# Time mixing: rows mixed ahead of one product with plain weights, and another order of the work

### What is the reference?

```python
x = x + _L1_attn_ref(_layernorm(x, axis=-1), Wk, Wv, Wr, Wo, tm_k, tm_v, tm_r, ...)
...
xs = jnp.pad(x, ((0, 0), (1, 0), (0, 0)))[:, :-1, :]     # the row before
xk = x * tm_k + xs * (1.0 - tm_k)                        # so too xv, xr
k = jnp.einsum('btd,ed->bte', xk, Wk)                    # so too v
r = jax.nn.sigmoid(jnp.einsum('btd,ed->bte', xr, Wr))
wkv = _wkv(time_decay, time_first, k, v)                 # recurrence over the rows
ln = layernorm(wkv) * ln_g + ln_b
return jnp.einsum('btd,ed->bte', r * ln, Wo)
```

### Which lines change?

The mixed rows are now made before the product. Each mixture x * tm + xs * (1 - tm) is taken as tm * (x - xs) + xs. `differ` makes x - xs, transposed, with two constant matrices on TensorE in the bank of the transpose; ScalarE scales it by tm (`scale`) and GpSimd adds the transposed previous row (`blend`). The product then has half the matmuls, with the loaded weights; `w_mixed` and its preparation are gone. Products come in the order k, v, r. The first gathered output is weighed and added by VectorE in one operation. x enters the bank of `shift` through an identity product, and ScalarE copies the bank to x. The product `e2v` moves on GpSimd from `clamp` to `divide`. `scores` is split into `tops` and `falls`, and several steps stand elsewhere in the list.

```diff
--- before.py
+++ after.py
@@ -1322,9 +1322,14 @@
                 pool.indirect_dma_start(k.y_dram, bass.IndirectOffsetOnAxis(ap=k.slot_of[:, done:done + 1], axis=0),
                                         yout[:, done % YB, :], None).then_inc(scattered[done % YB], 16)
             if r and t == SCATTER_LAG:
+                pool.memset(r.less_last[:], 0.0).then_inc(r_edges, 1)
+                pool.affine_select(out=r.less_prior[:], in_=m.ident[:], compare_op=ALU.not_equal, fill=-1.0, base=1,
+                                   pattern=[[-1, P]], channel_multiplier=1)
                 pool.memset(r.cen_other[:], -1.0 / D)
                 pool.memset(r.mean_of[:], 1.0 / D).then_inc(r_edges, 1)
-                pool.wait_ge(r_edges, 1)
+                pool.wait_ge(r_edges, 2)
+                pool.affine_select(out=r.less_last[:], in_=r.less_last[:], compare_op=ALU.not_equal, fill=-1.0, base=1 - P,
+                                   pattern=[[-P, P]], channel_multiplier=1)
                 pool.tensor_tensor(r.cen_same[:], m.ident[:], r.mean_of[:], ALU.subtract)
         for z in range(YB):
             pool.wait_ge(scattered[z], 16 * ((NTL - z + YB - 1) // YB))
@@ -1495,19 +1500,12 @@
                 if n == 0:
                     dve.wait_ge(r_loaded, 16 * 11)
                     dve.wait_ge(decay_grown, 1)
-                    dve.tensor_scalar(r.tm_less[:], r.tm[:], -1.0, 1.0, ALU.mult, ALU.add).then_inc(sign_done, 1)
                     dve.tensor_scalar(r.gain[:], r.gain[:], 0.5, None, ALU.mult).then_inc(sign_done, 1)
                     dve.tensor_scalar(r.shift[:], r.shift[:], 0.5, None, ALU.mult).then_inc(sign_done, 1)
                     dve.tensor_scalar(r.grown[:], r.grown[:], -1.0, None, ALU.mult)
-                elif 1 <= n <= 3 * KB:
-                    kind, kb = (n - 1) // KB, (n - 1) % KB
-                    dve.wait_ge(sign_done, 3)
-                    dve.tensor_scalar(r.w_mixed[:, kind, 0, kb, :], r.w_stage[:, kind, kb, :], r.tm[:, kind, kb:kb + 1], None,
-                                      ALU.mult)
-                    dve.tensor_scalar(r.w_mixed[:, kind, 1, kb, :], r.w_stage[:, kind, kb, :], r.tm_less[:, kind, kb:kb + 1], None,
-                                      ALU.mult)
-                elif 3 * KB < n <= 4 * KB:
-                    eb = n - 1 - 3 * KB
+                elif 1 <= n <= KB:
+                    eb = n - 1
+                    dve.wait_ge(sign_done, 2)
                     dve.tensor_scalar(r.wo_gain[:, eb, :], r.w_stage[:, 3, eb, :], r.gain[:, eb:eb + 1], None, ALU.mult)
                     dve.tensor_scalar(r.wo_shift[:, eb, :], r.w_stage[:, 3, eb, :], r.shift[:, eb:eb + 1], None, ALU.mult)
...
@@ -1587,7 +1586,8 @@
     y_at = lambda b: slice(b % YB * S, b % YB * S + S)
     ve_in, less_mean, neg_mean = sb("ve_in", [P, NT]), sb("less_mean", [P, NT]), sb("neg_mean", [P, NT])
     xn = sb("xn", [P, S, D])
-    xt = sb("xt", [P, 2, KB, T + 1])
+    xt, mixed = sb("xt", [P, 2, KB, T + 1]), sb("mixed", [P, 3, KB, T])
+    bias_stage = sb("bias_stage", [2, v.experts, D])
 
     kt, ku, vs = sb("kt", [P, 2, EB, T + 1]), sb("ku", [P, EB, T]), sb("vs", [P, EB, T])
     th, s1 = sb("th", [P, EB, T]), sb("s1", [P, 2, EB, T])
...
@@ -1615,6 +1615,10 @@
         def front(b):
             w.turn(b)
             w.take_x(b)
+
+        def mix(b, kind):
+            w.scale(b, kind)
+            w.blend(b, kind)
 
         w.weigh(0)
         w.gather_up(0)
@@ -1625,6 +1629,9 @@
         w.stats(1)
         w.norm(0)
         front(0)
+        w.differ(0)
+        for kind in range(3):
+            mix(0, kind)
         w.weigh(2)
         w.root(1)
         w.norm(1)
@@ -1636,21 +1643,34 @@
                 front(b + 1)
             if b > 0:
                 w.centre(b - 1)
-            w.scores(b)
+            w.tops(b)
+            if b + 1 < B:
+                w.differ(b + 1)
             if b > 0:
                 w.square(b - 1)
-            w.grow(b)
-            if b + 2 < B:
-                w.root(b + 2)
-            w.gap(b)
-            if b > 0:
                 w.gate(b - 1)
                 w.shift(b - 1)
+            if b + 1 < B:
+                mix(b + 1, 0)
+            w.falls(b)
+            if b + 1 < B:
+                w.scale(b + 1, 1)
+            w.grow(b)
+            w.gap(b)
             w.clamp(b)
+            if b + 1 < B:
+                w.blend(b + 1, 1)
+                mix(b + 1, 2)
             if b > 0:
                 w.add_shift(b - 1)
                 w.project(b - 1)
                 w.deviate(b - 1)
+            if b > 0 and b + 2 < B:
+                w.stats(b + 2)
+            if b + 2 < B:
+                w.root(b + 2)
+            if b > 1:
+                w.level(b - 2)
             if b + 2 < B:
                 w.norm(b + 2)
             if b + 3 < B:
@@ -1663,12 +1683,8 @@
             w.divide(b)
             if b + 3 < B:
                 w.gather_up(b + 3)
-            if b > 1:
-                w.level(b - 2)
             if b > 0:
                 w.add(b - 1)
-            if b + 3 < B:
-                w.stats(b + 3)
         for step in (w.centre, w.square, w.gate, w.shift, w.add_shift, w.project, w.deviate, w.vary):
             step(B - 1)
         w.level(B - 2)
...
@@ -1734,7 +1753,7 @@
         class PE(Work):
             def turn(self, b):
                 pe.wait_ge(done["xn_ready"], b + 1)
-                at_least(pe, done["xt_ready"], b)
+                at_least(pe, done["scaled_r"], b)
                 for kb in range(KB):
                     for s in range(S):
                         last = pe.transpose(bank(0)[:, (kb * S + s) * P:(kb * S + s + 1) * P],
@@ -1742,16 +1761,26 @@
                 last.then_inc(done["xt_in_psum"], 1)
 
             def products(self, b):
-                pe.wait_ge(done["xt_ready"], b + 1)
-                for kind, free, made in ((2, "th_done", "r_done"), (0, "ku_ready", "k_done"), (1, "v_ready", "v_done")):
+                for kind, here_now, free, made in ((0, "mixed_k", "ku_ready", "k_done"), (1, "mixed_v", "v_ready", "v_done"),
+                                                   (2, "mixed_r", "th_done", "r_done")):
+                    pe.wait_ge(done[here_now], b + 1)
                     at_least(pe, done[free], b)
                     for eb in range(EB):
-                        for j in range(2 * KB):
+                        for kb in range(KB):
                             last = pe.matmul(bank(1 + kind)[:, eb * T:(eb + 1) * T],
-                                             r.w_mixed[:, kind, j // KB, j % KB, eb * P:(eb + 1) * P],
-                                             xt[:, b % 2, j % KB, 1 - j // KB:T + 1 - j // KB],
-                                             start=(j == 0), stop=(j == 2 * KB - 1))
+                                             r.w_stage[:, kind, kb, eb * P:(eb + 1) * P], mixed[:, kind, kb, :],
+                                             start=(kb == 0), stop=(kb == KB - 1))
                     last.then_inc(done[made], 1)
+
+            def differ(self, b):
+                pe.wait_ge(done["xt_ready"], b + 1)
+                for kb in range(KB):
+                    for s in range(S):
+                        to = bank(0)[:, (kb * S + s) * P:(kb * S + s + 1) * P]
+                        last = pe.matmul(to, xn[:, s, kb * P:(kb + 1) * P], r.less_prior[:], start=True, stop=(s == 0))
+                        if s > 0:
+                            last = pe.matmul(to, xn[:, s - 1, kb * P:(kb + 1) * P], r.less_last[:], start=False, stop=True)
+                last.then_inc(done["turned"], 1)
 
             def centre(self, b):
                 pe.wait_ge(done["wkv_done"], b + 1)
@@ -1767,9 +1796,11 @@
                 pe.wait_ge(done["s1_done"], b + 1)
                 at_least(pe, done["shift_added"], b)
                 for s in range(S):
+                    to = bank(7)[:, s * D:(s + 1) * D]
+                    pe.matmul(to, m.ident[:], m.x_res[:, S * b + s, :], start=True, stop=False)
                     for eb in range(EB):
-                        last = pe.matmul(bank(7)[:, s * D:(s + 1) * D], s1[:, b % 2, eb, s * P:(s + 1) * P],
-                                         r.wo_shift[:, eb, :], start=(eb == 0), stop=(eb == EB - 1))
+                        last = pe.matmul(to, s1[:, b % 2, eb, s * P:(s + 1) * P], r.wo_shift[:, eb, :],
+                                         start=False, stop=(eb == EB - 1))
                 last.then_inc(done["shifted"], 1)
 
             def project(self, b):
@@ -1797,16 +1828,15 @@
     def _(act):
         class Act(Work):
             def weigh(self, b):
-                for c, made in ((0, "first_weighed"), (1, "second_weighed")):
-                    act.wait_ge(here[c][b], 16)
-                    for s in range(S):
-                        y_t = y[:, c, b % YB * S + s, :]
```

(89 more changed lines are left out.)

### What did one profiled run look like?

One profiled execution on the slowest core, in us unless ns is written; L12 is line 12 of the kernel. 1 busy time (PEld: TensorE's weight loads), 2 busy tenths in 40 slices (PEclk: granted clock), 3 DMA queues, 4 the chain that ended last, 5 costly groups with the idle time before them and its releaser, 6 DMA issues. The chain is left out here.

```text
span 777.8 us, 13632 instructions
## 1 busy us (share of the span) xinstructions
PE 661.0 (85%) x4281; PEld 546.8 (70%) x4281; DVE 536.1 (69%) x1087; ACT 344.5 (44%) x731; POOL 342.4 (44%) x320
## 2 busy tenths in 40 slices
PE   4889999859998999999993789999956729999960
PEld 3556665439896888888883678888855727888850
DVE  4678888956574555544441478999895776888856
ACT  1567777725411333333333465554422713545530
POOL 6877876000031333333224355666441016777630
PEclk9799999976997999999998799999986558999995
DMA  6700000011010311111103941000002102333319
GB/s 225 276 1 2 2 2 1 2 51 61 1 35 28 102 56 56 55 55 56 42 28 116 362 161 40 1 1 1 0 1 69 41 7 89 102 97 102 90 60 312
DMA packets 37184, 54.22 MB, mean 70 GB/s; under 512 B 6644, under 2 KB 28918, under 8 KB 36982
## 3 DMA queue, kind: packets, MB, share of 16 engines
q1 hardware_dynamic: 27832, 31.78, 12.1%
q0 software_dynamic: 7104, 19.41, 7.9%
q10 hardware_dynamic: 2176, 2.10, 0.8%
HBM read 37.28 MB, written 15.99 MB: 68 GB/s over the span
## 5 line engine op out<-in xcount | busy, mean ns | idle before, releaser
L1750 PE MATMUL banks<-r_xt,r_w_mixed 128*128 128x256 f32 x384 | 87.6, 388 | 1.4 <-ACT r_xt L1819 1.4
L1750 PEld LDWEIGHTS banks<-r_xt,r_w_mixed 128*128 128x128 f32 x384 | 73.8, 194 | 12.8 <-ACT r_xt L1819 2.1
L1462 DVE SCALAR_TENSOR_TENSOR f0x_s<-f0x_th,banks 128x512 f32<-128x512 f32 x35 | 24.1, 687 | 84.8 <-ACT f0x_th L1421 84.8
L1322 POOL DMA_INDIRECT f_y<-f0x_yout,f_slot_of x35 | 34.6, 987 | 99.4 <-ACT f0x_yout L1437 99.4
L1309 POOL DMA_INDIRECT f0x_xg<-f_xn,f_token_of x35 | 34.8, 994 | 78.4 <-DVE f_slot_of L934 53.6
L1309 POOL DMA_INDIRECT f1x_xg<-f_xn,f_token_of x39 | 39.5, 1012 | 52.7 <-DVE f1k_total L944 41.1
L1421 ACT ACTIVATE f0x_th<-banks 128x512 f32<-128x512 f32 x35 | 21.0, 600 | 88.4 <-PE banks L1373 88.4
L573 DVE TENSOR_REDUCE a_ssum<-a_e 128x6 f32<-128x1536 f32 x32 | 55.9, 1748 | 2.5 <-ACT a_e L459 2.3
L1373 PE MATMUL banks<-f_w_hi,f0x_xt_hi 128*128 x140 | 56.1, 401 | 0.7 <-ACT f0x_xt_hi L1412 0.7
L1373 PE MATMUL banks<-f_w_lo,f0x_xt_hi 128*128 x140 | 56.2, 402 | 0.0
L1373 PE MATMUL banks<-f_w_hi,f0x_xt_lo 128*128 x140 | 55.9, 399 | 0.0
(11 more groups left out here) (340 smaller groups left out, 1899.2 us busy)
## 6 DMA issues: line engine op xcount, KB each, us to landing
f_w_lo<-in_f_w13T SPq DMA_DIRECT2D x4, 2048.0 KB, 11.5
r_y<-f_y SPq DMA_DIRECT2D x16, 256.0 KB, 5.1
f_w_lo<-in_f_w2T SPq DMA_DIRECT2D x4, 512.0 KB
f_xn<-f0r_xn SPq DMA_DIRECT2D x8, 256.0 KB
f_b<-in_f_b SPq DMA_DIRECT2D x1, 2048.0 KB, 10.8
f_w_lo<-in_f_w2T SPq DMA_DIRECT2D x2, 1024.0 KB, 11.6
f_xn<-f1r_xn SPq DMA_DIRECT2D x8, 256.0 KB
f1c_y<-f_y SPq DMA_DIRECT2D x8, 256.0 KB, 7.6
```

The costliest lines, as they stand in the source:

```text
L1322: pool.indirect_dma_start(k.y_dram, bass.IndirectOffsetOnAxis(ap=k.slot_of[:, done:done + 1], axis=0), yout[:, done % YB, :], None).then_i ...
L1750: last = pe.matmul(bank(1 + kind)[:, eb * T:(eb + 1) * T], r.w_mixed[:, kind, j // KB, j % KB, eb * P:(eb + 1) * P], xt[:, b % 2, j % KB, ...
```

### What were the times without the change?

| what | before |
|---|---|
| median time | 780.31 us |
| profiled execution, time and span | 779.83 us, 777.8 us |
| TensorE busy (matmul) | 661.0 us, 85% |
| VectorE busy | 536.1 us, 69% |
| ScalarE busy | 344.5 us, 44% |
| GpSimd busy | 342.4 us, 44% |
| mixing products (L1750), busy | 87.6 us, 384 passes |

### What was predicted before the run?

The prediction took VectorE to set the pace (17.14 us busy in a period of 18.1 us), with GpSimd's longer chain delaying wkv. About 1 us in four or five periods gave 780.3 + 5 = 785.3 us; predicted 785 us, range 777 to 792.

### Faster or slower?

The edit cost 2.4% of the run time.

The changed kernel takes 797.74 us (median of 10 runs, 793.74 to 799.74); beside it the kernel before took 777.56 us. The ratio is 1.0245, 95% interval 1.0218 to 1.0271: 2.4% slower, about 20 us.

What follows compares the result with a forecast made beforehand.

Steps and rivals of the forecast that it cites:

- VectorE sets the pace, so TensorE's 5.3 us in a period are worth little.: Full period: halved mixing products take 5.3 us from TensorE, but VectorE, busy 17.14 of 18.1 us, doesn't wait for them.
- The differences and the identity product: New TensorE work in each period, said to give back about 2.2 us of the 5.3 us taken away.
- VectorE's own work stays the same or falls by 0.4 us.: VectorE in a period: loses add_shift (0.68 us), gains first gathered row sum, two passes of about 0.45 us.
- The gap of 0.69 us before the scans goes.: VectorE's one gap in a period, 0.69 us ahead of the scans, was said most likely to vanish.
- GpSimd's chain ends some 1.7 us after the reciprocal.: Three blends in GpSimd's chain start e1a some 1.3 us late; wkv starts some 1.7 us after the reciprocal's end.
- The place of e2v: GpSimd: e2v, before done ahead (1.71 us), now follows e1a; three operations of 1.2 us stand where two stood.
- A full period costs about 1 us more, in four or five periods: 5 us.: Net cost of the change per full period, about 1 us in four or five periods, 5 us added to 780.3 us.
- The clock: TensorE, idle some 4 us in a period, might get a lower clock, making the kernel slower; no size given.
- The first block costs about 1 us, and earlier k products give some back.: First block: blends delay third gathering and first scan by about 1 us; earlier k products and shorter gathering give some back.
- The tail adds 0.5 us.: The tail, with its longer shift product, was said to add 0.5 us.

### Why was the prediction wrong?

The forecast was slower, by 5 us to 785 us with a range up to 792 us, and slower had a chance of one half; measured were 20 us, to 797.7 us. The direction held and the size did not. In the words of this part, a period is the time from one block's quotient wkv to the next; ahead of it stand on VectorE the gate (centred rows times r), the scans, the denominator den and the reciprocal, and on GpSimd the sc product, which the scans need, the blends, and e1a, e2v and their sum num, which wkv needs.

**The main cause of the outcome is the work that the change puts on GpSimd, in a stage whose pace VectorE sets.** Three sums of 128x512 (the blends), 1.2 to 1.6 us each, were added in each block. With these sums cut to two columns and all waits kept, the changed kernel fell by 23.6 us, from 797.7 to 774.1 us. Added alone to the kernel before, with nobody waiting for them, such sums cost 15.5 us (795.1 beside 779.6 us). They act on VectorE in two ways. One is direct: an instruction of VectorE that reads two operands from SBUF took up to about 1 us longer for each GpSimd sum or product of 128x512 that it met. The same four scans took 2.44 us with none beside them, 3.47 us with one, 4.34 us with two blends; in the kernel before with the sums added, 2.14 us of such lengthening was the whole growth of the period that was read. The other is waiting: in the changed kernel the work of VectorE stayed at 17.2 us in a period and its waits rose from 0.69 to 3.33 us, and with the sums cut both fell, to 15.8 and 1.1 us in a period of 17.1 us at full clock. The Trainium skill, "SBUF — State Buffer", section "Who interferes with whom", says that a VectorE instruction with two SBUF inputs contends with a GpSimd instruction that reads SBUF, and that one with at most one such input, outside the modes that use both of VectorE's ports, doesn't. For the scans and den (two inputs) and the reciprocal (one input, 3.35 us beside GpSimd's work in every run) the traces agree. But a tiny operation with one tensor input (128x2) was held too, 0.98 instead of 0.17 us; in which mode it ran, no run here shows.

**The second cause is TensorE's clock.** Halving the mixing products left TensorE idle 4.1 us in a period, right before the centring, and the granted clock was 0.50 in the stretch that followed (1.2 GHz); the centring took 3.8 instead of 1.9 us and the gate waited 1.02 us for it. With eight idle products put into that gap the clock stayed at 1.00, the period fell from 20.8 to 19.0 us and the kernel to 786.5 us, 11.2 us less. The Trainium skill, "TensorE: Matmul & The Clock Gate", section "Part 1: The HAM clock gate", calls the lower rate the default that activity releases; the traces agree. The two causes overlap (23.6 + 11.2 us is more than the 20 us lost): an earlier centring also moves a blend away from the scans, and shorter periods leave TensorE less idle. The rest of the change gains something too, since with the sums cut the kernel is 5.5 us faster than the one before.

Step by step:

- *VectorE sets the pace, so TensorE's 5.3 us in a period are worth little.* Right. Taking only that work away from the kernel before gave 5.2 us in all, not in a period. The differences and the identity product give back 3.2 us at full clock, not 2.2 us; as TensorE still had idle time in a period, this made no part of the loss that shows.
- *VectorE's own work stays the same or falls by 0.4 us.* Nearly right in sum, 17.24 us for 17.14 us in a period, but partly by luck, as its parts moved in ways that the forecast didn't name: the scans went from 3.47 to 4.34 us, while wkv (0.96 to 0.69 us) and a tiny operation (0.96 to 0.17 us) lost their neighbours on GpSimd.
- *The gap of 0.69 us before the scans goes.* Wrong, it grew to 1.29 us. A scaling of 0.8 us stood ahead of the exponential on ScalarE. This was no cause either: with the two swapped the gap went, the tiny operation took 0.98 us in its place, and the time stayed at 797.8 us.
- *GpSimd's chain ends some 1.7 us after the reciprocal.* The right wait, over-sized: 1.02 us. e1a started 0.49 us after the start of the reciprocal instead of 1.3 us. The place of e2v, half of this argument, sets 0.4 us of that wait but not the time: with e2v back in front the kernel took 796.4 us, no change outside the spread of the runs.
- ***A full period costs about 1 us more, in four or five periods: 5 us.* This is the step that failed.** The period of which the profile is shown grew by 2.65 us, and it was not four or five periods but all seven that grew, by 17.0 us together. The sum held one of VectorE's three waits (for num). The clock was named ("would make it slower") and got no price, though it brought 1.02 us at the gate; and the blends were costed as time on GpSimd, with their own 1.2 to 1.7 us, but not as time on VectorE, although that effect was in the scans of 3.47 us beside e2v already; with nothing of 128x512 beside them they take 2.44 us.
- *The first block costs about 1 us, and earlier k products give some back.* Under-sized, and left out of the sum, which adds the 5 us of the periods alone: +4.8 us to the first wkv. k did come 1.4 us earlier (440.90 instead of 442.33 us), but VectorE didn't: its third statistics waited for GpSimd's third gathering behind three blends, until 441.12 instead of 437.06 us.
- *The tail adds 0.5 us.* Right, 0.6 us, though it isn't in the sum either.

What stays open is how the 20 us divide between the two causes and the new waits; the runs show each one's effect in its own surroundings, and they don't add up. No run had both the sums cut and the clock held up.

### What carries over to other kernels?

Work moved from a nearly full engine to an idle one is free only if the idle one doesn't disturb the engine that sets the pace: for each instruction that is added on GpSimd, look in the timeline for the VectorE instructions beside it that read two operands from SBUF, and add up to about the length of the GpSimd instruction to the path of VectorE (here 0.9 to 1.1 us for a sum of 1.2 us). Before taking work from TensorE, look at who waits for it right behind the gap that this leaves: a gap of some 4 us was followed by half the clock, and a few useless products in it won 11.2 us. When the engine that sets the pace keeps its busy time and the period grows, write down its waits before and after; here they gave the whole difference. Then compare its single instructions too, as an equal sum hid scans that were 0.9 us longer.

### What did the runs show of the hardware that was not expected?

- VectorE's lengthening comes in steps of about 1 us for one GpSimd instruction of 1.2 us, and it also hits the smallest ones, with one tensor input: an operation on 128x2 took 0.98 us beside the sc product and 0.17 us alone. In four kernels such an operation ended 0.03 us or less after the GpSimd instruction beside it (in the kernel before at 513.36 us, 0.02 us after a sum that ran from 511.74 for 1.60 us).
- It works both ways: e2v took 1.71 us beside the scans in the kernel before and 1.27 us in its new place beside the reciprocal, and a blend took 1.89 us beside dif (128x512, two inputs) and 1.2 us with no such instruction beside it.
- The granted clock isn't the same in periods of equal work: with GpSimd's sums cut, it was 0.91 in one period (18.4 us) and 1.00 in its neighbours (17.1 us), although TensorE was idle for 2.97 us both ahead of the centring that ran at half clock (from 491.45 us) and ahead of one at full clock (from 526.98 us). In the kernel before with half its mixing products it was 0.73 in one period and 0.91 in the next.
